# Sorting edges on 128 partitions, dense loads of edge attributes, and 628-wide one-hot sources counted in two halves

**Profile.** One profiled execution on the slowest core, in us unless ns is written; L12 is line 12 of the kernel. 1 busy time (PEld: TensorE's weight loads), 2 busy tenths in 40 slices (PEclk: granted clock), 3 DMA queues, 4 the chain that ended last, 5 costly groups with the idle time before them and its releaser, 6 DMA issues.

```text
span 1719.2 us, 25160 instructions
## 1 busy us (share of the span) xinstructions
PE 1449.5 (84%) x6866; PEld 1130.5 (66%) x6866; DVE 1020.3 (59%) x1977; ACT 794.7 (46%) x1694; POOL 437.1 (25%) x391
## 2 busy tenths in 40 slices
PE   0766888949999979999748999999886999899886
PEld 0644666738777768888624555555665889879885
DVE  6801111116666676675747888889315777578766
ACT  0312333316666653343305666666234568438640
POOL 1676866820000010000006666666000000000000
PEclk9977999979999989999878999999896999899978
DMA  7445555544000013333236776667201100100200
GB/s 255 135 109 168 168 146 166 154 125 179 8 0 0 0 53 121 115 114 119 57 117 179 198 208 196 195 199 205 59 0 49 50 12 2 68 25 1 99 1 30
DMA packets 77843, 175.56 MB, mean 102 GB/s; under 512 B 14419, under 2 KB 28231, under 8 KB 73438
## 3 DMA queue, kind: packets, MB, share of 16 engines
q1 hardware_dynamic: 53870, 116.04, 19.8%
q0 software_dynamic: 23920, 58.85, 13.3%
HBM read 137.68 MB, written 37.00 MB: 102 GB/s over the span
## 4 chain that ended last, share of the span: by engine, by line
PE 58%; DMA 19%; DVE 9%; SPq 6%; issue 4%; ACT 3%; POOL 1%; DVEq 0%; POOLq 0%; PEldq 0%; ACTq 0%
DMA x_times_w<-annex 12%; PE PS L675 11%; PE PS L616 9%; PE PS L1541 7%; PE PS L609 4%; DMA arena<-x_plus_b_e,xT 4%; SPq L443 3%; PE PS L1591 3%; PE PS L1616 3%; PE PS L1602 2%; PE PS L588 2%; DMA xT<-sorted_rows 2%; PE PS L1224 2%; PE PS L1291 2%; PE PS L1281 2%
## 5 line engine op out<-in xcount | busy, mean ns | idle before, releaser
L1185 POOL DMA_INDIRECT arena<-x_plus_b_e,xT x203 | 199.0, 980 | 382.5 <-DMA xT<-sorted_rows 303.5
L537 POOL DMA_INDIRECT sorted_rows<-annex,pairs x160 | 196.8, 1230 | 80.0 <-issue 80.0
L588 PE MATMUL PS<-mat_hi,x_hi 128*125 128x512 f32 x340 | 144.5, 425 | 61.7 <-ACT annex L706 49.1
L1377 DVE TENSOR_TENSOR arena<-PS,arena 128x512 f32<-128x512 f32 x203 | 140.3, 691 | 36.4 <-PE PS L1216 15.2
L588 PE MATMUL PS<-mat_lo,x_hi 128*125 128x512 f32 x340 | 140.6, 414 | 0.0
L588 PE MATMUL PS<-mat_hi,x_lo 128*125 128x512 f32 x340 | 140.3, 413 | 0.0
L609 PE MATMUL PS<-hot_src,hot_dst 128*125 128x512 f32 (+1 forms) x400 | 105.6, 346 | 28.7 <-DVE hot_src L917 28.7
L588 PEld LDWEIGHTS PS<-mat_hi,x_hi 128*125 128x125 f32 x340 | 67.0, 197 | 91.2 <-ACT annex L706 62.1
L1215 PE MATMUL PS<-w_e_hi,attr_t 128*128 128x512 f32 x203 | 123.2, 607 | 0.0
L748 ACT ACTIVATE hot_hi<-hot_dst,w_hi 128x125 fp32r<-128x125 f32 x200 | 80.3, 402 | 80.6 <-PE PS L616 43.7
L1224 PE MATMUL PS<-arena,hot_dst 128*125 128x512 f32 x200 | 108.8, 626 | 0.0
(11 more groups left out here) (293 smaller groups left out, 3720.2 us busy)
## 6 DMA issues: line engine op xcount, KB each, us to landing
x_times_w<-annex SPq DMA_DIRECT2D x85, 250.0 KB
arena<-x_times_w SPq DMA_DIRECT2D x17, 1250.0 KB
wadj<-in_L_W_rel SPq DMA_DIRECT2D x8, 1024.0 KB, 16.6
arena<-in_L_W_rel SPq DMA_DIRECT2D x8, 1024.0 KB, 14.8
sorted_rows<-wadj SPq DMA_DIRECT2D x16, 442.0 KB, 5.0
xT<-sorted_rows SPq DMA_DIRECT2D x103, 68.0 KB
annex<-sorted_rows SPq DMA_DIRECT2D x5, 1360.0 KB, 5.8
annex<-in_edge_attr SPq DMA_DIRECT2D x4, 1250.0 KB
```

What stands on the lines that cost most here:

```text
L537: g.indirect_dma_start(out=table, out_offset=bass.IndirectOffsetOnAxis(ap=pos_i[:, c:c + 1], axis=0), in_=rows[:, c, :], in_offset=None).t ...
L588: mm = nc.tensor.matmul(PS[0:T, bank_of(j, t), :], a[:, at:at + T], b[:, k, :], start=(k == 0 and n == 0), stop=(k == KD - 1 and n == 2))
L1185: g.indirect_dma_start(out=x_src[:, j, :], out_offset=None, in_=xb_rows, in_offset=bass.IndirectOffsetOnAxis(ap=row_buf[:, j, SRCI:SRCI + ...
L1377: v.tensor_tensor(msg_in[:, j % 4, :], PS[:, edge_bank(j), :], x_src[:, j, :], ALU.add).then_inc(msg_sum, 1)
```

**Timings so far.**

| what | value |
|---|---|
| time, three runs | 1712.49, 1715.98, 1722.16 us (median 1715.98) |
| the profiled execution | 1720.95 us, span 1719.2 us |
| busy over the span | PE 1449.5 us (84%), DVE 1020.3, ACT 794.7, POOL 437.1 |
| x (input) landed, first transposes start | 38.87 us |
| first product's matmuls start | 47.0 us |
| slots of the sort known on VectorE | 81.3 us |
| GpSimd's scatters, issued | from 87.87 us to 364.4 us: 160, 196.8 us busy and 80.0 us idle in between |
| last product stored, then sorted table's first part read | 377.3 us, 383.5 us |
| first count matmul | 385.7 us |
| counting, VectorE per chunk | 541 ns (source one-hot) + 287 ns (destination) |
| counting, ScalarE per chunk | 402 + 387 ns (two scaled one-hots), and 662 ns for a copy every fifth chunk |

**Task.**

```python
# block 0: relations (8 types, 2 directions)
H_all = einsum('rod,nd->rno', W_rel, x) + b_rel          # 16 products and one with W_self
agg = segment_sum(H_all[rel, tails], heads) + segment_sum(H_all[rel + 8, heads], tails)
x = layernorm(x + relu(x @ W_self.T + b_self + agg))
# block 1: low rank, weighted adjacency
support = (x @ U * s) @ Vt
x = layernorm(x + relu(segment_sum(support[dst] * edge_weight[:, None], src) + bias))
# block 2: edge messages
msg = relu(x[src] + edge_attr @ W_e + b_e)               # edge_attr: 20,000 x 64
h = (1 + eps) * x + segment_sum(msg, dst)
x = layernorm(x + silu(bn(silu(bn(h @ W1 + b1)) @ W2 + b2)))
# block 3: two layers of attention over the edges' node pairs, then an MLP
```

**Modification.**

- The sort uses 128 partitions: 156 columns of 128 edges and one last column of 32, whose other 96 rows go to spare slots. Scatters fall from 160 to 157. The edge lists come in eight transfers where they came in four.
- x and W_self are loaded ahead of the clearing of the table; they were loaded behind it.
- The attributes were loaded by SyncE's queue in four transfers straight into rows of 68 words (256 bytes in a piece). Now ScalarE's queue loads them in 13 transfers of 12 columns into two dense buffers (3,072 bytes in a piece), and ScalarE copies each into the rows, all 13 ahead of its loop over the products.
- The low part of x is made on GpSimd, from a second copy that ScalarE makes; it was made on VectorE from PSUM. GpSimd splits two weight matrices ahead of its scatters, where it split three.
- The source one-hot has 628 columns, and every count matmul pair is 314 + 314 columns where it was 512 + 114. Counts and weighted adjacency are kept with rows of 628.
- In the last block two semaphores become one that the layers' projections already use.

```diff
-EC = E // T
+WHOLE = E // P
+REST = E - WHOLE * P
+EC = WHOLE + 1
...
-HALVES_P = ((0, 512), (512, NP - 512))
+NH = 314
+NQ = 2 * NH
 HALVES_B = ((0, 512), (512, N - 512))
+NO_TYPE = G * R
...
-BY_POOL = 3
+BY_POOL = 2
...
-PARTS = 4
+PART = 12
...
-        rows = view(annex, 0, [EC, ROW], T)
-        hot = place("hot", [T, G, EC], F16, arena_at)
-        keep = place("keep", [T, G, EC], F16, arena_at + G * EC // 2)
-        rank = view(arena, G * EC, [G, EC], T)
+        rows = view(annex, 0, [EC, ROW])
...
-        slots_f = xT[:, 960:960 + G]
+        spare_slot = xT[:, 944:945]
+        slots_f = xT[:, 460:460 + G]
+        staged = [view(xT, 960 + n * PART * EA, [PART, EA]) for n in range(2)]
...
-        hot_src = place("hot_src", [P, 4, NP], FR, xT_at)
+        hot_src = place("hot_src", [P, 4, NQ], FR, xT_at)
...
+        product = view(annex, up(EC * ROW), [NT, D], T)
+        x_raw = view(annex, up(EC * ROW), [KD * N])
...
         def sync_sort(sp):
+            sp.wait_ge(tail_set, 2)
+            whole = P * WHOLE
             for tile_to, row in ((src_i, src), (dst_i, dst), (typ_i, edge_type), (wgt, edge_weight)):
-                sp.dma_start(tile_to, row.rearrange("(p c) -> p c", p=T)).then_inc(edges_in, 16)
+                sp.dma_start(tile_to[:, 0:WHOLE], row[0:whole].rearrange("(p c) -> p c", c=WHOLE)).then_inc(edges_in, 16)
+                sp.dma_start(tile_to[0:REST, WHOLE:EC], row[whole:E].rearrange("(p c) -> p c", c=1)).then_inc(edges_in, 16)
+            sp.dma_start(xN[0:T, :, :], x.rearrange("(t p) d -> p t d", p=T)).then_inc(x_in, 16)
+            sp.dma_start(mat[0], p0["W_self"]).then_inc(mat_in[0], 16)
             sp.wait_ge(pad_ready, 1)
             piece = CHX // PIECES * ROW
-            for n in range(PIECES):
-                sp.dma_start(table_p[:, n * piece:(n + 1) * piece],
-                             pad.rearrange("p c e -> p (c e)")).then_inc(cleared, 16)
-            sp.dma_start(xN[0:T, :, :], x.rearrange("(t p) d -> p t d", p=T)).then_inc(x_in, 16)
-            sp.dma_start(mat[0], p0["W_self"]).then_inc(mat_in[0], 16)
+
+            def clear(first, last_):
+                for n in range(first, last_):
+                    sp.dma_start(table_p[:, n * piece:(n + 1) * piece],
+                                 pad.rearrange("p c e -> p (c e)")).then_inc(cleared, 16)
+
+            clear(0, PIECES // 2)
             sp.dma_start(mat[1], p0["W_rel"][0]).then_inc(mat_in[1], 16)
...
+            clear(PIECES // 2, PIECES)
+            sp.wait_ge(tail_cleared, 1)
+            sp.dma_start(rows[0:REST, WHOLE:EC, 0:EA], edge_attr[whole:E, :].rearrange("(p c) e -> p c e", c=1)
+                         ).then_inc(tail_in, 16)
...
             sp.wait_ge(mat_lo_ready, KD)
             sp.dma_start(mat[0], p0["W_rel"][1]).then_inc(mat_in[0], 16)
-            load_attr(1)
             store(0)
             sp.wait_ge(mat_lo_ready, 2 * KD)
             sp.dma_start(mat[1], p0["W_rel"][2]).then_inc(mat_in[1], 16)
-            load_attr(2)
             store(1)
-            load_attr(3)
...
             g.memset(keep[:, :, 0:1], 0.0).then_inc(keep_ready, 1)
+            g.memset(rows[:, WHOLE:EC, 0:EA], 0.0).then_inc(tail_cleared, 1)
+            for b in range(NT):
+                pool.wait_ge(xt_ready, b + 1)
+                pool.wait_ge(x_raw_out, b + 1)
+                at = slice(b * 4 * T, (b + 1) * 4 * T)
+                g.tensor_tensor(x_lo[:, at], x_raw[:, at], x_hi[:, at].bitcast(F32), ALU.subtract).then_inc(x_split, 1)
             for i in range(BY_POOL):
                 split_rest(pool, g, i, i % 2)
...
             for c in range(EC):
-                if c % (EC // PARTS) == 0:
-                    pool.wait_ge(attr_in[c // (EC // PARTS)], 16)
+                if c == WHOLE:
+                    pool.wait_ge(tail_in, 16)
+                elif c % PART == 0:
+                    pool.wait_ge(attr_kept, c // PART + 1)
                 g.indirect_dma_start(out=table, out_offset=bass.IndirectOffsetOnAxis(ap=pos_i[:, c:c + 1], axis=0),
                                      in_=rows[:, c, :], in_offset=None).then_inc(scattered, 16)
...
             pe.wait_ge(ranked, 1)
-            nc.tensor.matmul(PS[0:T, 7, 0:G], before, cnt[0:T, :], start=True, stop=True)
-            nc.tensor.matmul(PS[:, 7, G:2 * G], ones_m, cnt[0:T, :], start=True, stop=True).then_inc(prefixed, 1)
-            pe.wait_ge(x_split, 1)
+            nc.tensor.matmul(PS[:, 7, 0:G], before, cnt, start=True, stop=True)
+            nc.tensor.matmul(PS[:, 7, G:2 * G], ones_m, cnt, start=True, stop=True).then_inc(prefixed, 1)
+            pe.wait_ge(x_split, NT)
             multiply(pe, 0, 0, first=True)
...
-                        for at, n in HALVES_P:
-                            mm(PS[0:T, bank + at // 512, 0:n], hot_dst[:, c % 4, 0:T], hot_src[:, c % 4, at:at + n],
+                        for h in range(2):
+                            mm(PS[0:T, bank + h, 0:NH], hot_dst[:, c % 4, 0:T], hot_src[:, c % 4, h * NH:(h + 1) * NH],
                                start=(i == 0), stop=(i == GC - 1))
                         pe.wait_ge(hot_scaled, t * TC + c + 1)
                         if c == 0:
                             pe.wait_ge(weights_out, t + 1)
                         for part in (hot_hi, hot_lo):
-                            for at, n in HALVES_P:
-                                ins = mm(PS[0:T, 4 + at // 512, 0:n], part[:, c % 4, 0:T], hot_src[:, c % 4, at:at + n],
+                            for h in range(2):
+                                ins = mm(PS[0:T, 4 + h, 0:NH], part[:, c % 4, 0:T], hot_src[:, c % 4, h * NH:(h + 1) * NH],
                                          start=(c == 0 and part is hot_hi), stop=(c == TC - 1 and part is hot_lo))
                         ins.then_inc(chunk_done, 1)
...
         def act_products(act):
+            by_column = edge_attr[0:P * WHOLE, :].rearrange("(p c) e -> p c e", c=WHOLE)
+
+            def load_attr(n):
+                act.dma_start(staged[n % 2], by_column[:, n * PART:(n + 1) * PART, :]).then_inc(attr_in[n % 2], 16)
+
+            load_attr(0)
+            load_attr(1)
             for b in range(NT):
                 act.wait_ge(xt_psum, b + 1)
                 nc.scalar.copy(x_hi[:, b * 4 * T:(b + 1) * 4 * T], PS[:, b, 0:4 * T]).then_inc(xt_ready, 1)
+                nc.scalar.copy(x_raw[:, b * 4 * T:(b + 1) * 4 * T], PS[:, b, 0:4 * T]).then_inc(x_raw_out, 1)
...
             act.wait_ge(mat_in[0], 16)
             for k in range(KD):
                 nc.scalar.copy(mat_hi[:, k, :], mat[0][:, k, :]).then_inc(mat_hi_ready, 1)
+            for n in range(WHOLE // PART):
+                act.wait_ge(attr_in[n % 2], n // 2 * 16 + 16)
+                nc.scalar.copy(rows[:, n * PART:(n + 1) * PART, 0:EA], staged[n % 2]).then_inc(attr_kept, 1)
+                if n + 2 < WHOLE // PART:
+                    act.wait_ge(attr_kept, n + 1)
+                    load_attr(n + 2)
             with act.Fori(0, R) as pair:
                 for j in range(2):
                     i = pair * 2 + j
...
-                    nc.scalar.copy(counts[0:T, ds((t * R + r) * N, N)], two_banks(r % 2 * 2, T)).then_inc(counts_out, 1)
+                    nc.scalar.copy(by_halves(counts[0:T, ds((t * R + r) * NQ, NQ)]), both_halves(r % 2 * 2)).then_inc(counts_out, 1)
...
+            for whole, value in ((src_i, 0), (dst_i, 0), (typ_i, NO_TYPE)):
+                ins = v.memset(whole[:, WHOLE:EC], value)
+            ins.then_inc(tail_set, 1)
+            v.memset(wgt[:, WHOLE:EC], 0.0).then_inc(tail_set, 1)
...
-            v.tensor_copy(cnt[0:T, :], rank[:, :, EC - 1:EC].rearrange("p g a -> p (g a)")).then_inc(ranked, 1)
-            dve.wait_ge(xt_ready, NT)
-            for b in range(NT):
-                at = slice(b * 4 * T, (b + 1) * 4 * T)
-                ins = v.tensor_tensor(x_lo[:, at], PS[:, b, 0:4 * T], x_hi[:, at].bitcast(F32), ALU.subtract)
-            ins.then_inc(x_split, 1)
+            v.tensor_copy(cnt, rank[:, :, EC - 1:EC].rearrange("p g a -> p (g a)")).then_inc(ranked, 1)
             for col, what in ((SRC, src_f), (DSTL, dst_l), (WGT, wgt)):
                 v.tensor_copy(rows[:, :, col:col + 1], what.unsqueeze(2))
             v.tensor_copy(rows[:, :, SRCI:SRCI + 1].bitcast(I32), src_i.unsqueeze(2)).then_inc(rows_ready, 1)
...
+            odd = typ_f[:, WHOLE:EC]
+            step(v.scalar_tensor_tensor(out=odd, in0=odd, scalar=float(NO_TYPE), in1=spare_slot, op0=ALU.is_equal, op1=ALU.mult))
+            step(v.tensor_tensor(slot_f[:, WHOLE:EC], slot_f[:, WHOLE:EC], odd, ALU.add))
...
             dve.wait_ge(product_psum, NT * (BY_POOL - 1) + 1)
+            split_rest(dve, v, BY_POOL, 0)
             with dve.Fori(0, (PRODUCTS - BY_POOL) // 2) as pair:
                 for j in range(2):
-                    split_rest(dve, v, pair * 2 + BY_POOL + j, (BY_POOL + j) % 2)
+                    split_rest(dve, v, pair * 2 + BY_POOL + 1 + j, 1 - j)
```

(102 more changed lines are left out.)

15 lines of the change are left out of this document (2 added, 13 removed).

**Predicted.** It took the sort stage to end when product stores and scatters are both done, and counting to be bound by TensorE. 1716 - 20 (sort) - 26 (counting) = 1670 us, with 1650 to 1696 in 8 of 10 cases.

**After the run.** Run time went down by 6.1%.

| | median of the runs, us | profiled span, us |
|---|---|---|
| before | 1716.56 (1712.49 to 1722.16, 4 runs) | 1719.2 |
| after | 1611.8 (1602.85 to 1618.88, 4 runs) | 1614.8 |

The ratio of after to before is 0.9393, with a 95% interval of 0.9362 to 0.9423: the kernel is 105 us faster, where 46 us were forecast and 1650 us was the lower end of the range. The profiled spans of the two kernels differ by 104.4 us, and their traces divide it as follows.

A forecast was written before the change was run, and what follows sets the result against it.

The forecast's parts named there:

- Direction: Whole kernel: faster, 1670 us from 1716; chance of faster by over 0.5% 0.92.
- Both stages named: The sort stage, expected to gain some 20 us, and the counting stage that follows, 26 us in the sum.
- Counting: Counting stage, bound by TensorE: a chunk's six matmuls take 0.87 us instead of 1.03, 30 us over 200 chunks.
- The row that it names: Timeline row of attention in the kernel before: two 314-column matmuls start 0.15 us apart.
- The 4 us set aside for ScalarE holding the pace: Counting: ScalarE, about 0.92 us a chunk or nearer 0.82 by overlap, may take back a few of the 30 us.
- the product rate: Sort stage: product 1 at about 68 us, 16 products at 17.3 us each, last store of 9 us, ending about 354 us.
- the scatter rate: Sort stage: scatters start near 78 us instead of 88; 157 at the old mean of 1.73 us end about 350 us.
- the early standstill: Sort stage, 60 to 120 us: only 147 product matmuls against 208 later, with small-piece attribute loads standing in SyncE's queue.
- The early starts: Sort stage: product 0 some 10 us earlier, product 1 at about 68 us, scatters near 78 us instead of 88.
- The other side: Sort stage ends some 35 us later, counting held by ScalarE, about 1730 us; chance of slower by over 0.5% 0.03.

**Why the forecast had the direction and the counting right, and the sort stage wrong by 50 us.**

**The main cause.** The sort's scatters and its attribute loads went from 125 rows or partitions to 128. With scatters of 125 rows put back alone (the rows of the last three partitions left out) the changed kernel took 1648.8 us instead of 1611.8; with attribute loads of 125 partitions put back alone (in 256-byte pieces, the other three partitions in a transfer of their own) 1650.0 us, where the same pieces on 128 partitions took 1613.4; with both 1669.8 us; with x and W_self behind the clearing as well 1682.1 us. So 58 us are the 125s, 12 us the order of the loads, and 35 us the equal halves of the counting (1646.5 us with 512 + 116 columns put back alone). The forecast counted the 128 rows only as three scatters fewer; for what the row count does to one scatter, one load and the stores beside them it had no term.

Added, 1611.8 + 70.3 + 34.7 = 1716.8 us, against 1716.6 us measured before the change. By the ratios to the kernel before timed beside each run, the two terms are 65 us, (0.9771 - 0.9393) x 1717, and 31 us, (0.9576 - 0.9393) x 1717: 96 of 104 us, with an interval of some 14 us either way on the larger. The closing of the sum to a microsecond is chance; that little is left over is not. The rest of the change in this stage (where x's low part is made, who splits the weights, 157 scatters for 160) was not put back; within that interval it may bring or cost some us.

**Direction: right.** Both stages named gained, and the rest of the kernel moved by 2 us.

**Counting: right in mechanism, short by 6 us.** The forecast took the cost of a 314-column matmul from attention, where TensorE already ran such ones, and expected a chunk at 0.87 us in place of 1.03. The row that it names gives 0.15 us, and six of these are 0.90 us; the 0.87 holds for 0.145 us, which the matmuls behind that row show. Its 0.15 us for the difference is 0.16, so 30 us should have been 32. The chunk measured 0.87 us and the stage gained 32 us of trace. The 4 us set aside for ScalarE holding the pace were not lost.

**Sort stage, the product rate: the step that failed.** The forecast had 16 products at 17.3 us each, the pace of before in a stretch without attribute loads, as though that were the pace of the work itself. It was a pace with waits in it: between 240 and 300 us TensorE stood 9.0 us for ScalarE's evictions, which waited 17.0 us there for the stores, and behind some of these waits TensorE ran at a lower clock. After waits of 1.97 and 1.59 us before 217.41 and 220.36 us, the clock granted was 0.50 from 222.2 to 224.3 us, with matmuls 0.43 us apart, and 1.00 from 224.8 us on, with matmuls 0.23 us apart. The timeline of the kernel before shows the change of pace (matmuls of a product):

```profile
223.93 0.63 PE L588 MATMUL PS<-mat_hi,x_lo 128*125 128x512 f32 x1
224.36 0.51 PE L588 MATMUL PS<-mat_hi,x_hi 128*125 128x512 f32 x1
224.71 0.39 PE L588 MATMUL PS<-mat_lo,x_hi 128*125 128x512 f32 x1
224.94 0.40 PE L588 MATMUL PS<-mat_hi,x_lo 128*125 128x512 f32 x1
225.17 0.39 PE L588 MATMUL PS<-mat_hi,x_hi 128*125 128x512 f32 x1
```

From 224.71 to 227.95 us they go on in 14 steps of 0.231 us, which is 13.9 us for a product of 60. In the changed kernel, where ScalarE waited 27.7 us for the stores in the whole stage instead of 85.2, a product took 14.1 us between 100 and 200 us; from the start of product 1 (65.5 us) to that of the last store (295.9 us) it is 14.4 us each. Over 16 products that is 16 x 2.9 = 46 us, all but one of the 47 us by which the products ended ahead of the forecast (307 us against 354). What set the wait for the stores was in part the scatters: with their 125 rows put back alone, 377 matmuls ran between 100 and 200 us where 426 did, 15.9 us a product, and the last store started 29 us later.

**Sort stage, the scatter rate: failed in the same way.** The forecast had 157 scatters at the old mean of 1.73 us. They took (281.5 - 71.7)/156 = 1.35 us, and with 125 rows put back alone 1.71 us. The scatter's own issue on GpSimd fell from 1.19 to 0.96 us, and each became 32 packets where it was 48. With 112 rows it stayed at 32 packets and the kernel took 1614.2 us (one run), so it is not that fewer rows cost more; that it is the division by 16 rests on these three counts alone.

Both rates had to fall for the gain. With the scatters' 125 rows alone put back the scatters ended the stage, the last issued at 338.7 us; with the attribute loads' 125 partitions alone put back the scatters kept their new pace (last issued at 277.9 us) and the stores ended it, the last starting at 333.3 us. In both runs the stage ended some 35 us later.

**Attribute loads: the forecast had the place right and the reason wrong.** It put the early standstill down to small pieces. Before, SyncE's queue was blocked for 24.5 us at the issue of a weight load while the DMA engines were busy to only 0.46, at 110 GB/s. With the small pieces on 128 partitions, the change kept its speed (1613.4 us), at a share of 0.69 and 202 GB/s behind the last of these loads; split into 112 + 16 partitions it took 1611.6 us. So the dense buffers and ScalarE's 13 copies bring no time on 128 partitions; they even start product 1 later, at 65.5 us instead of 59.2. Whether dense pieces would have helped on 125 partitions was not run. The Trainium skill, on the page "DMA: Bandwidth & Descriptors", section "Why a DMA increments its semaphore by 16 and not by 1", says that a transfer is spread over the largest number of engines up to 16 that divides the sizes of its slowest dimension; by that rule 125 partitions use 5 engines and 128 or 112 use 16. The trace agrees: in the kernel before, from 22 to 26 us, with the clearing done, the load of x on 125 partitions under way, that of W_self just being issued and the attribute loads not yet, the share was 0.32, at 115 GB/s, against 1.03 and 401 GB/s between 20 and 38 us of the changed kernel, whose clears and attribute loads have 128 partitions. By that rule a count such as 120, with 15 engines, would also do; no run here tried one. The product stores still have 125 partitions in both kernels, which was not varied.

**The early starts: about right.** Product 0 was expected some 10 us earlier and started at 38.2 us instead of 47.0. Product 1 was expected at 68 us and started at 65.5. Scatters were expected from 78 us and started at 71.7.

**The other side** had GpSimd's subtractions stalled beside VectorE, and ScalarE's copies holding the first eviction beyond 110 us. The stall was there (the first of five subtractions, beside VectorE's long scan, took 9.5 us, the others 1.24 each), but the eviction came at 65.0 us.

**What stays open.** Why the two 125s together cost 58 us and not 37 or 73 was not isolated. Both act on the stores: the last one starts 29 us later with the scatters' 125 rows alone, 37 us with the attribute loads' 125 partitions alone, 54 us with both (ScalarE's waits for the stores: 55.7, 61.0 and 80.4 us, where the changed kernel has 27.7). How they act on them, through the shared DMA engines or otherwise, is not shown.

**What to carry to other kernels.**

Before taking a stage's present pace as the pace of its work, look at how far its matmuls stand apart when nothing holds them; the difference is what faster transfers can return at most. Look at the row count of transfers and scatters before their piece size: here 125 rows in place of 128 or 112, which 16 divides, cost 36 to 37 us on either path, while 256-byte pieces in place of 3,072-byte ones cost nothing on 128 partitions. And where a row of 626 columns needs two matmuls, cut it in the middle: 512 + 116 columns cost 35 us more than 314 + 314 over 200 chunks.

**What the runs showed of the hardware that was not expected.**

- A scatter of 125 rows costs GpSimd 1.19 us and makes 48 packets; one of 112 or 128 rows costs 0.94 to 0.96 us and makes 32.
- A matmul of 114 columns is dear: a pair of 512 + 114 columns takes 0.343 us in the counting before, of which the 512 take 0.232 by the products' spacing, so 0.11 us are the 114's by difference; a 314-column one takes 0.145 us. Per column 114 cost twice as much as 314 or 512 (0.97 ns against 0.46 and 0.45). The Trainium skill, page "TensorE: Matmul & The Clock Gate", section "Back-to-back issue gap", says that the spacing of matmuls is set by the weight load and the matmul together, which fits this; no run here separated the two.
- GpSimd and VectorE hold each other up, and in these traces the short operation waits for the long one. GpSimd's first subtraction of 500 columns for x's low part stood beside VectorE's scan over 6,280 columns and the copy behind it and took 9.5 us; the other four, after these, took 1.24 us each, as did those of 512 columns that followed. The scan itself took 13.2 us, no longer than in proportion to the 13.5 us for 6,400 columns before, with GpSimd idle. Beside GpSimd's subtractions, in turn, VectorE's short operations on 40 columns took 1.0 to 1.3 us each, as long as one subtraction, where they took 0.18 to 0.24 us before. The timeline of the changed kernel, where the first line is the group of five:

```profile
22.39 14.44 POOL L551 TENSOR_TENSOR x_lo<-annex,x_hi 128x500 fp32r<-128x500 f32 x5 [13.66 <-ACT annex L734]
36.79 4.96 POOL L521 TENSOR_TENSOR mat_lo<-arena,mat_hi 128x512 fp32r<-128x512 f32 x4
...
38.12 1.20 DVE L894 CAST pairs<-pairs 128x40 f32<-128x40 int32 x1
39.36 1.26 DVE L895 TENSOR_TENSOR_SCAN pairs<-pairs 128x40 f32<-128x40 f32 x1
```

  The Trainium skill, page "GPSIMD Engine Reference", section "Specifications", says that the two share their interfaces to SBUF; the trace agrees, with 9.5 us against 1.24 on the one side and 1.0 to 1.3 against 0.18 to 0.24 on the other.
